# Row normalisation as one ScalarE activation, gate and rounding work spread over other engines, with a new order and new PSUM banks

**Profile.** One profiled execution on the slowest core, in us unless ns is written; L12 is line 12 of the kernel. 1 busy time (PEld: TensorE's weight loads), 2 busy tenths in 40 slices (PEclk: granted clock), 3 DMA queues, 4 the chain that ended last, 5 costly groups with the idle time before them and its releaser, 6 DMA issues. The chain is left out here.

```text
span 510.4 us, 14211 instructions
## 1 busy us (share of the span) xinstructions
PE 444.5 (87%) x5240; PEld 383.2 (75%) x5240; DVE 331.5 (65%) x878; ACT 302.2 (59%) x703; POOL 371.5 (73%) x469
## 2 busy tenths in 40 slices
PE   3478899999998989999999989899999999989661
PEld 2257698878787979888887879797888878867440
DVE  2313558685959586876868595968677685958432
ACT  1324457575756666575857565666657575836455
POOL 5116659697987878787978788787879797867432
PEclk9857999999999999999999999999999999999865
DMA  8510101010101010111101010101001000000000
GB/s 280 238 34 16 35 14 37 12 39 18 42 13 49 13 47 3 30 33 27 34 23 37 15 42 10 47 10 40 7 25 32 25 22 19 16 22 3 12 10 10
DMA packets 20411, 18.43 MB, mean 36 GB/s; under 512 B 5513, under 2 KB 19474, under 8 KB 19986
## 3 DMA queue, kind: packets, MB, share of 16 engines
q1 hardware_dynamic: 20370, 17.88, 11.5%
HBM read 12.70 MB, written 2.10 MB: 29 GB/s over the span
## 5 line engine op out<-in xcount | busy, mean ns | idle before, releaser
L472 POOL TENSOR_TENSOR bm<-rel_sb,mask_neg 128x512 f32<-128x512 f32 x64 | 80.3, 1278 | 0.0
L1145 PE MATMUL bank<-w_sb,h 128*128 128x256 f32 x288 | 71.1, 384 | 8.3 <-ACT qT L662 8.3
L486 POOL TENSOR_TENSOR a_t<-a_t,a_nm 128x512 f32<-128x512 f32 x64 | 65.9, 1039 | 16.4 <-DVE a_nm L783 16.3
L1140 PEld LDWEIGHTS bank<-f_xt,w_sb 128*128 128x128 f32 x576 | 67.1, 196 | 8.3 <-ACT a_v L595 8.1
L1140 PE MATMUL bank<-f_xt,w_sb 128*128 128x128 f32 x576 | 70.2, 282 | 2.2 <-ACT a_v L595 2.0
L1145 PEld LDWEIGHTS bank<-w_sb,h 128*128 128x128 f32 x288 | 52.3, 190 | 19.8 <-issue 7.4
L656 ACT ACTIVATE h<-bank,col 128x128 f32<-128x128 f32 x144 | 39.7, 353 | 34.5 <-PE bank L1140 34.5
L878 DVE SCALAR_TENSOR_TENSOR acc<-bank,cf,acc 128x256 f32<-128x256 f32 x112 | 54.1, 483 | 9.2 <-DVE acc L878 1.8
L509 POOL TENSOR_TENSOR act<-lsp,half 128x8 f32<-128x8 f32 x16 | 26.7, 1666 | 25.0 <-DVE lsp L842 25.0
L777 DVE TENSOR_TENSOR a_t<-bank,bm 128x512 f32<-128x512 f32 x64 | 43.4, 680 | 0.4 <-PE bank L1052 0.4
L449 POOL TENSOR_SCALAR a_xn<-x,a_mv,a_rstd 128x256 f32<-128x256 f32 x32 | 39.4, 1232 | 5.3 <-POOL a_rstd L435 3.7
(11 more groups left out here) (132 smaller groups left out, 950.3 us busy)
## 6 DMA issues: line engine op xcount, KB each, us to landing
a_ctx<-in_ctxT_dram SPq DMA_DIRECT2D x32, 128.0 KB, 2.1
a_vb<-a_v SPq DMA_DIRECT2D x96, 25.5 KB, 1.9
w_sb<-in_weights_dram SPq DMA_DIRECT2D x1, 2304.0 KB, 12.4
x<-in_x_dram SPq DMA_DIRECT2D x16, 128.0 KB, 2.1
out_dram<-y SPq DMA_DIRECT2D x16, 128.0 KB, 1.7
w_sb<-in_weights_dram SPq DMA_DIRECT2D x2, 512.0 KB, 6.8
rel_sb<-in_rel_dram SPq DMA_DIRECT2D x1, 1024.0 KB, 13.0
w_sb<-in_weights_dram SPq DMA_DIRECT2D x1, 1024.0 KB, 15.1
```

The costliest lines, as they stand in the source:

```text
L472: g.tensor_tensor(bm[:, UH * u:UH * (u + 1), :], rel_sb[:, UH * u:UH * (u + 1), :], mask_neg[:, None, :].to_broadcast([P, UH, S]), ALU.add ...
L486: g.tensor_tensor(A1.t[:, u, :, :], A1.t[:, u, :, :], A1.nm[:, UH * u:UH * (u + 1), None].to_broadcast([P, UH, S]), ALU.add).then_inc(A1.s ...
L1140: n = t.matmul(o, wslice(off, k, 0, HID, HID), FN.xt[:, k, :], start=(k == 0), stop=(k == KC - 1))
L1145: return t.matmul(home[:, half_ * D:(half_ + 1) * D], h[par][:, e, :], wslice(2 * ATT_W + W1_W, e, 0, D, D), start=first, stop=True)
```

**Old kernel.**

| | before |
|---|---|
| median of 3 runs | 509.53 us (509.31 to 510.56) |
| profiled execution's own time, span | 512.54 us, 510.4 us |
| busy over the span: PE, DVE, ACT, POOL | 444.5 (87%), 331.5 (65%), 302.2 (59%), 371.5 (73%) us |
| PE busy in 0 to 20, 20 to 40, 40 to 60 us | 8.17, 11.31, 17.78 us |
| PE busy in 100 to 200, 200 to 300, 300 to 400 us | 94.35, 94.87, 95.33 us |
| PE busy in 440 to 460, 460 to 480, 480 to 511 us | 17.83, 16.82, 12.40 us |
| granted TensorE clock, 100 to 400 us | 1.00 |
| one pass of ScalarE over 128x256 from PSUM (qT) | 384 ns |
| ends of the chain of waits | last qT done at 505.02 us, then four table loads of ScalarE to 510.2 us |

**Reference program.**

```python
def _layernorm(x, axis=-1, eps=1e-05):
    m = jnp.mean(x, axis=axis, keepdims=True)
    v = jnp.var(x, axis=axis, keepdims=True)
    return (x - m) / jnp.sqrt(v + eps)
...
# L0 attention: 16 heads of 16, each row sees itself and the 15 rows before it
# L0 ffn: 8 experts and a shared one, hidden width 128
activation = jnp.sqrt(jax.nn.softplus(logits))
top_vals, top_idx = jax.lax.top_k(activation, K)          # K = 2
...
# L1 attention: softmax(q k / 4 + rel_bias, masked) v
# L1 ffn
lhs_scale = _absmax_scale(lhs, (2,))                      # max(amax, 1e-12) / 127
q_lhs = jnp.clip(jnp.round(lhs / lhs_scale), -INT8_MAX, INT8_MAX).astype(jnp.int8)
acc = jax.lax.dot_general(q_lhs, q_rhs, (((2,), (0,)), ((), ())), preferred_element_type=jnp.int32)
return acc.astype(jnp.float32) * lhs_scale * rhs_scale
...
x = x + jnp.tanh(g_xattn[0]) * _L0_xattn_ref(_layernorm(x, axis=-1), ctx_1024, ...)
x = x + jnp.tanh(g_ffn[0]) * _L0_ffn_ref(_layernorm(x, axis=-1), ...)
x = x + jnp.tanh(g_xattn[1]) * _L1_xattn_ref(_layernorm(x, axis=-1), ctx_1024, ...)
x = x + jnp.tanh(g_ffn[1]) * _L1_ffn_ref(_layernorm(x, axis=-1), L1_ffn_rhs)
```

**Patch.**

`(x - mean) * rstd` was one GpSimd instruction with two column operands. Now GpSimd computes `shift = -mean * rstd`, one column, and ScalarE computes `x * rstd + shift` as an activation with a column scale and a column bias. The absolute value of the logits goes to ScalarE and the sums of softplus to GpSimd; two of the three rounding passes of the int8 rows go from VectorE to ScalarE. The two top values are put into `rep` by a reduction over an axis of length one in place of a copy. All five engine lists are ordered anew, the pipeline has one more step, and the PSUM banks and with them the `freed` waits are assigned anew. The diff, cut: of the lists only TensorE's is shown.

```diff
 ROW, NROW = row_consts()
-LAG = 5
+LAG = 6
...
-        N_T = {A0.norm: bank[3], FN: bank[4], A1.norm: bank[5]}
-        QK0, V0, QK1, V1 = bank[6], bank[7], bank[0], bank[1]
-        S0, T0, AV0 = (bank[2], bank[0], bank[3], bank[0]), (bank[5], bank[3]), bank[7]
-        S1 = (bank[3], bank[6], bank[5], bank[4])
-        T1 = (bank[0], bank[1], bank[0], bank[6])
-        OA, OG = bank[1], bank[7]
-        O_T = (bank[6], bank[4])
-        Y0, Y1 = bank[1], bank[1]
-        LG, GT, YS = bank[4], bank[1], bank[1]
-        HID_ = (bank[1], bank[7], bank[2])
-        YE = (bank[3], bank[6], bank[2], bank[4])
-        QT, QM = bank[6], bank[4]
-        RHS_T, RHS_S = bank[0], bank[1]
...
+        N_T = {A0.norm: bank[1], FN: bank[3], A1.norm: bank[7]}
+        QK0, V0, QK1, V1 = bank[0], bank[3], bank[2], bank[4]
+        S0, T0, AV0 = (bank[1], bank[3], bank[4], bank[7]), (bank[7], bank[4]), bank[0]
+        S1 = (bank[0], bank[5], bank[6], bank[1])
+        T1 = (bank[5], bank[6], bank[3], bank[5])
+        OA, OG = bank[1], bank[6]
+        O_T = (bank[2], bank[6])
+        Y0, Y1 = bank[0], bank[6]
+        LG, GT, YS = bank[5], bank[3], bank[3]
+        HID_ = (bank[4], bank[5], bank[2])
+        YE = (bank[4], bank[1], bank[0], bank[2])
+        QT, QM = bank[7], bank[5]
+        RHS_T, RHS_S = bank[2], bank[4]
...
                 g.tensor_scalar(N.ve[:, :], N.mv[:, 1:2], EPS, None, ALU.add).then_inc(N.ve_ready, 1)
                 upto(pool, N.ve_ready, b)
                 g.tensor_tensor(N.rstd[:, :], N.ve[:, :], minus_half[:, :], ALU.pow).then_inc(N.rstd_ready, 1)
...
-            def normalise(b, par, N):
-
...
+                upto(pool, N.rstd_ready, b)
                 apart(pool)
-                g.tensor_scalar(N.xn[:, :], source(par, N)[:, :], N.mv[:, 0:1], N.rstd[:, 0:1], ALU.subtract,
-                                ALU.mult).then_inc(N.xn_ready, 1)
+                g.tensor_scalar(N.shift[:, :], N.mv[:, 0:1], N.rstd[:, 0:1], -1.0, ALU.mult,
+                                ALU.mult).then_inc(N.shift_ready, 1)
...
+                g.tensor_scalar(above[:, :], lg[:, :], 0.0, None, ALU.max).then_inc(above_ready, 1)
+
+            def softplus(b, par):
+
+                upto(pool, lln_ready, b)
+                upto(pool, lost_ready, b)
+                upto(pool, above_ready, b)
+                apart(pool)
+                g.tensor_tensor(lmax[:, :], above[:, :], lln[:, :], ALU.add).then_inc(lmax_ready, 1)
+                upto(pool, lost_ready, b)
+                upto(pool, lmax_ready, b)
+                apart(pool)
+                g.tensor_tensor(lsp[:, :], lmax[:, :], lost[:, :], ALU.add).then_inc(lsp_ready, 1)
...
+            def normalise(b, par, N):
+
+                if N is A0.norm:
+                    upto(act, A0.norm.shift_ready, b)
+                if N is FN:
+                    upto(act, FN.shift_ready, b)
+                if N is A1.norm:
+                    upto(act, A1.norm.shift_ready, b)
+                if N is QN:
+                    upto(act, QN.shift_ready, b)
+                a.activation(N.xn[:, :], source(par, N)[:, :], ACT.Identity, bias=N.shift[:, 0:1],
+                             scale=N.rstd[:, 0:1]).then_inc(N.xn_ready, 1)
+
...
             def softplus_exp(b, par):

+                upto(act, lg_ready, b)
+                a.activation(lab[:, :], lg[:, :], ACT.Abs).then_inc(lab_ready, 1)
                 upto(act, lab_ready, b)
                 a.activation(lex[:, :], lab[:, :], ACT.Exp, scale=-1.0).then_inc(lex_ready, 1)

...
+            def rounded(b, par):
+
+                upto(act, rsc_ready, b)
+                a.activation(qf[:, :], QN.xn[:, :], ACT.Copy, bias=ROUND, scale=rsc[:, 0:1]).then_inc(qf_ready, 1)
+
+            def integers(b, par):
+
+                upto(act, qc_ready, b)
+                a.activation(qb[:, :], qc[:, :], ACT.Copy, bias=-ROUND).then_inc(qb_ready, 1)
+
...
-                upto(dve, lg_ready, b)
-                v.scalar_tensor_tensor(out=lab[:, :], in0=lg[:, :], scalar=-1.0, in1=lg[:, :], op0=ALU.mult,
-                                       op1=ALU.max).then_inc(lab_ready, 1)
-
-            def softplus(b, par):
-
-                upto(dve, lln_ready, b)
-                upto(dve, lost_ready, b)
-                v.scalar_tensor_tensor(out=lmax[:, :], in0=lg[:, :], scalar=0.0, in1=lln[:, :], op0=ALU.max,
-                                       op1=ALU.add).then_inc(lmax_ready, 1)
-                upto(dve, lost_ready, b)
-                upto(dve, lmax_ready, b)
-                apart(dve)
-                v.tensor_tensor(lsp[:, :], lmax[:, :], lost[:, :], ALU.add).then_inc(lsp_ready, 1)
...
-                v.tensor_copy(rep8[:, 0:2], mx8[:, 0:2]).then_inc(rep_ready, 1)
+                v.tensor_reduce(rep8[:, 0:2], mx8[:, 0:2, None], AX_X, ALU.max).then_inc(rep_ready, 1)
...
-            def quantise(b, par):
+            def levels(b, par):

...
@@ -887,13 +909,12 @@
                 v.tensor_scalar(lsc[:, :], am[:, :], 1e-12, 1.0 / 127.0, ALU.max, ALU.mult).then_inc(lsc_ready, 1)
                 upto(dve, lsc_ready, b)
                 v.reciprocal(rsc[:, :], lsc[:, :]).then_inc(rsc_ready, 1)
-                upto(dve, rsc_ready, b)
-                v.tensor_scalar(qf[:, :], QN.xn[:, :], rsc[:, 0:1], ROUND, ALU.mult, ALU.add).then_inc(qf_ready, 1)
+
+            def clipped(b, par):
+
                 upto(dve, qf_ready, b)
                 v.tensor_scalar(qc[:, :], qf[:, :], ROUND + 127.0, ROUND - 127.0, ALU.min,
                                 ALU.max).then_inc(qc_ready, 1)
-                upto(dve, qc_ready, b)
-                v.tensor_scalar(qb[:, :], qc[:, :], ROUND, None, ALU.subtract).then_inc(qb_ready, 1)

...
             def step(s, par):
+                at(s, par, 2, gates_t)
+                at(s, par, 2, hidden, 2)
+                at(s, par, 2, shared_out)
+                at(s, par, 2, pair_out, 0)
+                at(s, par, 2, pair_out, 1)
+                at(s, par, 2, pair_out, 2)
+                at(s, par, 3, weights_t1, 0)
+                at(s, par, 1, weights_t0, 0)
+                at(s, par, 3, weights_t1, 1)
+                at(s, par, 1, weights_t0, 1)
+                at(s, par, 2, pair_out, 3)
                 at(s, par, 3, weights_t1, 2)
                 at(s, par, 3, weights_t1, 3)
+                at(s, par, 3, weighted1, 0)
                 at(s, par, 1, weighted0, 0)
                 at(s, par, 1, weighted0, 1)
-                at(s, par, 3, weighted1, 0)
                 at(s, par, 3, weighted1, 1)
                 at(s, par, 3, weighted1, 2)
                 at(s, par, 3, weighted1, 3)
-                at(s, par, 4, q_mm)
-                at(s, par, 0, norm_t, A0.norm)
+                at(s, par, 4, q_t)
+                at(s, par, 0, vproj, A0)
                 at(s, par, 1, out_t, A0)
                 at(s, par, 3, gathered_t)
+                at(s, par, 0, norm_t, A0.norm)
+                at(s, par, 1, out_proj, A0)
+                at(s, par, 2, vproj, A1)
                 at(s, par, 2, norm_t, A1.norm)
-                at(s, par, 1, out_proj, A0)
-                at(s, par, 3, out_t, A1)
                 at(s, par, 0, qk, A0)
                 if type(s) is int and s == 0:
                     rhs_transposed()
-                at(s, par, 3, out_proj, A1)
+                at(s, par, 4, q_mm)
+                at(s, par, 3, out_t, A1)
                 at(s, par, 2, qk, A1)
                 at(s, par, 1, norm_t, FN)
-                at(s, par, 0, vproj, A0)
+                at(s, par, 3, out_proj, A1)
                 at(s, par, 1, logits)
-                at(s, par, 2, vproj, A1)
                 at(s, par, 0, scores0, 0)
                 at(s, par, 0, scores0, 1)
+                at(s, par, 0, scores0, 2)
+                at(s, par, 0, scores0, 3)
                 at(s, par, 2, scores1, 0)
                 at(s, par, 2, scores1, 1)
                 at(s, par, 2, scores1, 2)
                 at(s, par, 2, scores1, 3)
                 at(s, par, 1, hidden, 0)
                 at(s, par, 1, hidden, 1)
-                at(s, par, 1, hidden, 2)
-                at(s, par, 1, gates_t)
-                at(s, par, 3, q_t)
-                at(s, par, 0, scores0, 2)
-                at(s, par, 0, scores0, 3)
-                at(s, par, 1, shared_out)
-                at(s, par, 1, pair_out, 0)
-                at(s, par, 1, pair_out, 1)
-                at(s, par, 1, pair_out, 2)
-                at(s, par, 2, weights_t1, 0)
-                at(s, par, 0, weights_t0, 0)
-                at(s, par, 2, weights_t1, 1)
-                at(s, par, 1, pair_out, 3)
-                at(s, par, 0, weights_t0, 1)

             run(pe, step)
```

More of the change, by code:

```diff
@@ L126, in __init__ @@
                 self.rstd = sb(f"{n}_rstd", [P, 1])
+                self.shift = sb(f"{n}_shift", [P, 1])
                 self.xn = sb(f"{n}_xn", [P, D])
@@ L132, in __init__ @@
                 self.rstd_ready = sem(f"{n}_rstd_ready")
```

(158 more changed lines are left out.)

35 lines of the change are left out of this document (3 added, 32 removed).

**Predicted.** TensorE was taken to bound the loop, busy 94 to 95 us of each 100. From 509.5 us, 16 us of loop waits and 3.5 us in the drain were to go, giving 490 us, 8 in 10 between 483 and 502.

**Effect.** Faster: a run takes 5.1% less time than it did.

The kernel after takes 483.81 us (median of 4 runs, 483.04 to 486.19) against 510.04 us on the same chip (509.31 to 511.45). The ratio is 0.949, interval 0.9449 to 0.9532: 26.2 us less.

The account below looks back on a forecast made before the run.

Parts of the forecast that it names:

- The two waits: TensorE in the loop: 0.71 us a step for expert weights (cf), 0.57 for qT behind a shared bank; the change touches both.
- 1.0 of the 1.28 us to go: Loop: of TensorE's two waits, 1.28 us a step together, 1.0 us goes; 16 x 1.0 = 16 us.
- TensorE's 26.4 us of matmuls: Loop: a step of 27.8 us holds some 26.4 us of matmuls on TensorE and 1.4 us of idle time.
- off the steady path: Loop: 64 row normalisations of 1.23 us, 79 us, leave GpSimd for ScalarE; this was held to be off the steady path.
- The charge on ScalarE: ScalarE: norms at about 0.38 us each plus two rounding passes a batch, about 40 us more on 302 busy, below TensorE.
- The drain's 3 to 4 us: Drain: norms on the chain some 0.6 us shorter each, three table loads behind the last qT instead of four; 3 to 4 us.
- The way to the other side: ScalarE delivers exps, gates or transposed rows late; TensorE waits 0.7 us more per step: 521 us; slower given 0.08.

**Why the prediction was right, and where its sum was off.**

It forecast 490 us from 510, 8 in 10 between 483 and 502, and the kernel takes 483.8, ratio 0.949 (0.9449 to 0.9532): in the range, at its lower end.

**The main cause: TensorE hardly waits in the loop any more.** Its idle time fell from 1.43 to 0.26 us a step and its busy time from 26.33 to 25.91 us; the step fell from 27.76 to 26.17 us. Over the 15 steps that is (1.17 + 0.42) x 15 = 23.9 us, and the trace shows 23.8 of the 26.2 us gained. The idle time, 17.6 us of it, is explained by the runs: several chains of other engines had ended at nearly the same time, each holding TensorE only as long as no other did.

- With the copy of the two top values into `rep` alone replaced by a reduction, the wait for the gates all but went and 503.7 us were left of 511.3.
- With the copy of the transposed int8 rows also put ahead of ScalarE's table load, that wait went too, and the time stayed at 503.9 us: TensorE now waited 0.4 us a step for a row norm in GpSimd's list.
- With the norms alone on ScalarE the old kernel took 514.0 us.
- With all three in the old order and the old banks it took 495.4 us, idle time 0.18 us a step.

What the rest of the change gives, from 495.4 to 483.8 us, is not taken apart by any run: the new order, the new banks, the gate and rounding passes on other engines and the additional step came together.

**The two waits were named rightly.** The prediction put 0.71 us a step on the expert weights and 0.57 us on the bank shared with the int8 rows and forecast that both would go. After the change neither is among TensorE's waits.

**"1.0 of the 1.28 us to go" came near by luck: 1.59 went, and not by these two waits alone.** The sum turned listed waits into time. Taken alone they did not turn into it: with both removed in the old order the step fell by 0.46 us, since the next chain stood close behind. It also held TensorE's 26.4 us of matmuls to be fixed. In the whole change idle time gave 1.17 us and busy time the other 0.42: in the old order, with the listed waits cleared, TensorE's busy time was still 26.41 us a step. What that 0.42 consists of stays open. One piece is visible: in the old order the weight loads of the hidden layer wait for the copy of the second attention's values, and from the scores ahead of it to the hidden layer pass 1.27 us in place of 1.10. This wait does not appear as idle time, since the ends of matmuls are modelled; between the starts of other groups of matmuls the time changed by up to 0.3 us a step, in both directions.

**Taking the norms off GpSimd as "off the steady path" was the step that failed.** GpSimd was 82% busy in the loop, but it works through one list in order. With the two other waits out of the way, its norm of the second attention arrived last, and moving the norms to ScalarE was then worth the way from 503.9 to 495.4 us, measured against 511.3 and 510.6 us. The place counts more than the engine, though. With the norms back on GpSimd in the new lists, one of them 1.24 us long ahead of the gates' operations, the kernel took 510.0 us; with GpSimd's list arranged for them it took 487.9 us at 88% busy, so near the 483.8 that the intervals overlap.

**The charge on ScalarE was right in sum, not in its terms.** Forecast were 40 us more, and its busy time rose by 344.4 - 302.2 = 42.2 us. But a norm takes 0.60 us, not the forecast 0.38: that was the time of a pass with no column operand. The norms and the two rounding passes add up to 38.4 + 14.9 = 53.3 us of instruction time; records of neighbouring ScalarE instructions overlap in the trace, and so the busy time rose by less. By the Trainium skill, ScalarE: Activation LUTs, section What ACT_TABLE_LOAD costs, every column operand of an activation adds some 93 ns; the trace agrees in kind, with 384 ns for none (from PSUM), 496 for the rounding pass with one and 600 for a norm with two.

**The drain's 3 to 4 us were right as a number only.** After the last gates 47.8 us became 44.3, 3.5 less. But from `rstd` to the end of a norm pass 1.10 us in place of 1.45, so a norm on the chain is 0.35 us shorter and not 0.6. Three table loads stand behind the last qT in place of four, as forecast, yet one now stands between the last norm and its rounding, so from the statistics of that norm to the end only 0.8 us were gained. The timeline of the kernel after, ScalarE:

```profile
474.15 0.60 ACT L568 ACTIVATE q_xn<-x,q_shift,q_rstd 128x256 f32<-128x256 f32 x1 [3.71 <-POOL q_shift L440]
474.76 1.28 ACT L552 ACT_TABLE_LOAD   x1
476.06 0.51 ACT L678 ACTIVATE qf<-q_xn,rsc 128x256 f32<-128x256 f32 x1
...
477.83 0.38 ACT L687 ACTIVATE qT<-bank 128x256 bf16<-128x256 bf16 x1 [0.48 <-PE bank L1187]
478.23 1.28 ACT L556 ACT_TABLE_LOAD   x1
...
479.52 1.28 ACT L552 ACT_TABLE_LOAD   x1
...
480.81 1.28 ACT L556 ACT_TABLE_LOAD   x1
```

The larger gain, 3.8 us, lies between the statistics of the int8 norms of the last two batches, 20.7 us apart before and 16.8 after, and goes with VectorE's order. Before, VectorE reads the last attention's scores behind the rounding of the int8 rows, 5.1 us after the statistics; after, it reads them 0.9 us after the statistics. Ahead of these statistics the drain lost 1.1 us, as much as a stalled clip costs there (last section). VectorE, before and then after:

```profile
478.25 0.43 DVE L745 BATCH_NORM_STATS2 q_stat<-x 128x6 f32<-128x256 f32 x1
...
483.35 1.28 DVE L777 TENSOR_TENSOR a_t<-bank,bm 128x512 f32<-128x512 f32 x2
```

```profile
454.97 0.43 DVE L779 BATCH_NORM_STATS2 q_stat<-x 128x6 f32<-128x256 f32 x1
...
455.84 1.29 DVE L813 TENSOR_TENSOR a_t<-bank,bm 128x512 f32<-128x512 f32 x2
```

With the norms alone on ScalarE in the old order the drain took 48.8 us, 1.0 more than before; two table loads stand there between the last norm and qT.

**The way to the other side**, a ScalarE that delivers late at 521 us, did not come in this order. With the norms alone moved in the old order it showed in small: the norms ahead of the gathered outputs' copy in ScalarE's list made TensorE wait 3.9 us in eleven steps.

**What to carry to other kernels.**

When one engine is 95% busy and the rest is spread over waits, several chains may be nearly of one length: take the listed wait away and the next one may stand close behind (of 0.57 us a step nothing came here once the first wait was gone), so cost a change by the second chain and not by the wait alone. An engine with 16% free time can still be last at one place, since it works in order: look at the time between its free moments there, and first try another place in its list. A VectorE copy beside a GpSimd operation may last as long as that operation (1.03 us in place of 0.16 here); in a chain that sets the end, write it as an operation that does not.

**What the runs showed that was not expected.**

The stall of the copy came back elsewhere: the clip into `qc` took 293 to 295 ns in the kernel before, where GpSimd stood idle beside it, and has a median of 1,350 ns after, where GpSimd's bias blocks run beside 14 of the 16. The timeline of the kernel after, once in the loop and once in the drain:

```profile
213.21 2.58 POOL L461 TENSOR_TENSOR bm<-rel_sb,mask_neg 128x512 f32<-128x512 f32 x2
...
213.56 1.09 DVE L916 TENSOR_SCALAR qc<-qf 128x256 f32<-128x256 f32 x1
...
445.14 1.36 DVE L916 TENSOR_SCALAR qc<-qf 128x256 f32<-128x256 f32 x1
...
446.42 0.47 DVE L900 SCALAR_TENSOR_TENSOR acc<-bank,cf,acc 128x256 f32<-128x256 f32 x1
```

In the loop no wait of TensorE is put down to `qc`. In the drain it is not free: the clip at 445.14 stands between two sums of the last expert results, on the chain of work that ends last, and is 1.1 us longer there than before. In the kernel with the norms on GpSimd and its list arranged for them, one clip of 3.31 us made TensorE wait 1.33 us for the int8 rows.

And the same matmuls keep TensorE busy between 25.9 and 26.8 us a step over these kernels (26.8 with the norms back on GpSimd), so the busy time that a profile shows for the bounding engine is no constant of the work.
